# Causal attention of a fused kernel: one product of scores, probabilities turned on TensorE, four images in a turn

**Trace summary.** One profiled execution on the slowest core, in us unless ns is written; L12 is line 12 of the kernel. 1 busy time (PEld: TensorE's weight loads), 2 busy tenths in 40 slices (PEclk: granted clock), 3 DMA queues, 4 the chain that ended last, 5 costly groups with the idle time before them and its releaser, 6 DMA issues. The chain is left out here.

```text
span 1140.9 us, 29004 instructions
## 1 busy us (share of the span) xinstructions
PE 1034.0 (91%) x11331; PEld 681.5 (60%) x11331; DVE 668.3 (59%) x1874; ACT 582.7 (51%) x1335; POOL 513.2 (45%) x675
## 2 busy tenths in 40 slices
PE   5999989799979799999999987888888888999998
PEld 2677755477745467776767754554545544466665
DVE  3899834499846456565656653774655556333333
ACT  1676633377633465666666644453444322465553
POOL 4666556487474455554545356242000000364532
PEclk9999999799989899999999997897999997899999
DMA  6500000000000000000000000000000000000000
GB/s 125 96 5 2 2 2 2 1 1 3 1 2 2 1 1 1 2 2 1 1 2 1 2 1 1 2 2 1 1 1 2 1 1 1 1 16 9 9 15 16
DMA packets 28390, 9.72 MB, mean 9 GB/s; under 512 B 26529, under 2 KB 28256, under 8 KB 28256
## 3 DMA queue, kind: packets, MB, share of 16 engines
q1 hardware_dynamic: 25232, 6.95, 2.9%
q10 hardware_dynamic: 3024, 0.92, 0.4%
HBM read 6.29 MB, written 1.57 MB: 7 GB/s over the span
## 5 line engine op out<-in xcount | busy, mean ns | idle before, releaser
L1141 POOL TENSOR_TENSOR fa_e<-fa_e,fa_rc 128x1024 f32<-128x1024 f32 x64 | 120.6, 1895 | 142.2 <-DVE fa_rc L1364 142.2
L1298 ACT ACTIVATE fa_e<-bank,fa_nm 128x256 f32<-128x256 f32 x256 | 118.9, 500 | 0.0
L164 POOL TENSOR_TENSOR ln_v<-MV,eps 128x2 f32<-128x2 f32 (+3 forms) x81 | 16.4, 203 | 162.6 <-DVE MV L201 89.7
L137 PE MATMUL bank<-hT,e_w 96*64 96x512 f32 x384 | 89.4, 600 | 0.0
L2149 ACT ACTIVATE ex_G<-bank,e_b 128x512 f32<-128x512 f32 x96 | 64.5, 687 | 47.3 <-PE bank L137 44.6
L2221 DVE SCALAR_TENSOR_TENSOR X<-bank,ex_L,X 128x96 f32<-128x96 f32 x128 | 31.7, 311 | 91.5 <-PE bank L137 85.0
L1358 DVE TENSOR_REDUCE fa_nm<-bank 128x4 f32<-128x1024 f32 x64 | 75.5, 1220 | 14.5 <-PE bank L1167 14.5
L2052 POOL TENSOR_TENSOR ex_tmp<-e_b,ex_L 128x384 f32<-128x384 f32 x8 | 6.7, 835 | 170.6 <-DVE ex_L L2209 170.6
L1871 ACT ACTIVATE ca_e<-bank 128x768 f32<-128x768 f32 x48 | 38.9, 811 | 82.0 <-PE bank L1680 82.0
L1953 DVE TENSOR_REDUCE ca_z<-bank 128x2 f32<-128x256 f32 x96 | 48.9, 552 | 50.9 <-PE bank L1680 50.9
L137 PEld LDWEIGHTS bank<-e_w,ex_G 128*64 128x64 f32 x1536 | 67.2, 137 | 17.2 <-issue 10.5
(11 more groups left out here) (253 smaller groups left out, 2500.4 us busy)
## 6 DMA issues: line engine op xcount, KB each, us to landing
out_tokens<-X SPq DMA_DIRECT2D x8, 192.0 KB, 2.1
X<-in_x SPq DMA_DIRECT2D x14, 96.0 KB, 3.4
e_w<-in_L_ffn_w SPq DMA_DIRECT2D x2, 576.0 KB
bias0r<-in_L_conv_rpb_table ACTq DMA_DIRECT2D x16, 24.0 KB
m0w<-in_L_conv_mlp_w SPq DMA_DIRECT2D x2, 144.0 KB
m1w<-in_L_conv_w SPq DMA_DIRECT2D x2, 144.0 KB
f_w<-in_L_ffn_W SPq DMA_DIRECT2D x2, 142.5 KB
mixer<-in_mixer SPq DMA_DIRECT2D x1, 256.0 KB
```

Of the source, the lines that this page charges most:

```text
L137: last = pe.matmul(out[columns], weights[:, columns], moving, **flags)
L1141: pool.tensor_tensor(e, e, r.broadcast_to([P, 4, TOK]), ALU.mult).then_inc(s["nrm"], 1)
L1298: last = act.activation(E[v % 4][:, i, c, :], bank[b + i][:, c * TOK:(c + 1) * TOK], ACT.Exp, bias=NM[v % 4][:, i, c:c + 1], accum_out=SU[ ...
```

**Old kernel.**

- median of 3 runs: 1141.38 us (1140.48 to 1141.67)
- the profiled execution's own time: 1142.76 us
- its span in the trace: 1140.9 us
- mean granted TensorE clock: 0.958 of full speed
- busy share: PE / DVE / ACT / POOL: 91% / 59% / 51% / 45%
- causal exponentials (48, 811 ns each), first and last start: 774.8 and 971.5 us

**Reference program.**

```python
t = t + _L2_ffn_ref(_ln_t(t), ...)          # stage ahead ("bf" in the kernel)
k = (x @ Wk).reshape(B, H, T, hs)           # x = _ln_t(t); the same for q and v
wei = jnp.einsum('bhtd,bhsd->bhts', q, k) * C ** (-0.5)
wei = jnp.where(jnp.tril(jnp.ones((T, T), dtype=bool)), wei, -jnp.inf)
wei = jax.nn.softmax(wei, axis=-1)
out = jnp.einsum('bhts,bhsd->bhtd', wei, v).reshape(B, T, C)
t = t + out @ Wp + bp                       # this case ("ca")
t = t + _L3_ffn_ref(_ln_t(t), ...)          # experts behind it ("ex")
```

**Change tried.** Scores are formed once, with queries down the partitions, for all four images of one head (a step). VectorE takes the row maxima, ScalarE exponentiates with the maximum as bias and sums each row in the same instruction, two images times two halves an instruction each, VectorE inverts the sums, GpSimd multiplies. TensorE then turns the probabilities, twelve 128x128 blocks a step in three banks (5, 6, 7), which VectorE copies to ET, one of two buffers. The values of a step are formed two loop passes behind its scores. Warming matmuls in this stage are dropped. Of the six projections of a turn, three are moved out of PSUM by ScalarE and three by VectorE. In the experts, the first token and gate banks are 4 and 5 in place of 6 and 7. Cut to its core (`landed` waits for the copy of a bank):

```diff
-    Z = [sb(f"z{i}", [P, 2, P]) for i in range(2)]
+    NM = [sb(f"nm{i}", [P, NJ, 2]) for i in range(2)]
+    SU = [sb(f"su{i}", [P, NJ, 2]) for i in range(2)]
+    RC = [sb(f"rc{i}", [P, NJ, 2, 1]) for i in range(2)]
     E = [sb(f"e{i}", [P, NJ, 3 * P]) for i in range(2)]
-    T1 = sb("t1", [P, TOK])
-    T2 = sb("t2", [P, TOK])
-    rc = sb("rc", [P, TOK // 32, 1])
+    ET = [sb(f"et{i}", [P, FILLS, 4 * P]) for i in range(2)]
...
+        def norm(m, i):
+            t = 2 * m + i
+            pool.wait_ge(prev["mv"], min(-(-NJ * (t + 1) // GT), GROUPS))
+            normalise(pool, k, s, t, NJ, k.Y[m % 2][:, NJ * i:NJ * i + NJ, :], k.bp3, 2 * (m - 1), NJ * t)
+        def probabilities(u, p):
+            pool.wait_ge(s["rec"], 2 * u + p + 1)
+            images = slice(2 * p, 2 * p + 2)
+            for c in range(2):
+                e = E[u % 2][:, images, keys(c)]
+                last = pool.tensor_tensor(e, e, RC[u % 2][:, images, c, :].broadcast_to([P, 2, (c + 1) * P]), ALU.mult)
+            last.then_inc(s["nrm"], 1)
         run = nxt.gpsimd(pool)
         for t in V:
             last = pool.memset(t[:], 0.0)
         last.then_inc(s["init"], 1)
...
         yield
         pool.wait_ge(prev["T"], GROUPS)
-        for m in range(NG):
-            pool.wait_ge(prev["mv"], min(-(-8 * (m + 1) // GT), GROUPS))
-            normalise(pool, k, s, m, 2 * NJ, k.Y[m % 2][:], k.bp3, 2 * (m - 1), 2 * NJ * m)
+        for m in range(3):
+            for i in range(2):
+                norm(m, i)
+        for u in range(STEPS):
+            for p in range(2):
+                probabilities(u, p)
+            if u in (7, 8):
+                norm(3, u - 7)
+            if u == 15:
+                next(run)
...
-        def shifted(u, p, c):
-        def masked(p, mask):
-        def products(u):
...
+        def scores(u, p):
+            n, h = u // H3, u % H3
+            if u == 0:
+                pe.wait_ge(s["abe"], 6)
+                if p:
+                    pe.wait_ge(s["v"], 3)
+            elif h == 0 and p == 0:
+                pe.wait_ge(s["abe"], 6 + 3 * n)
+                pe.wait_ge(s["abd"], 3 * n)
+            after(pe, s["exp"], 2 * (u - 1) + p + 1)
             for c in range(2):
-        def maxima_t(u):
-        def values(step):
...
+                for j in range(2 * p, 2 * p + 2):
+                    pe.matmul(bank[j][:, keys(c)], A[n % 2][strip(j, D3), cols(h, c, c + 1)], B[n % 2][strip(j, D3), cols(h, 0, c + 1)],
+                              start=(c == 0), stop=False, skip_group_check=True)
+        def masks(p):
+            for j in range(2 * p, 2 * p + 2):
+                last = pe.matmul(bank[j][:].rearrange("p (a c) -> p a c", a=2)[:, :, 0:P], k.identb[:],
+                                 k.causal[:, None, :].broadcast_to([P, 2, P]), start=False, stop=True, skip_group_check=True)
+            last.then_inc(s["sc"], 1)
...
+            for b in range(4):
+                j, part = divmod(4 * f + b, 3)
+                last = pe.transpose(bank[5 + f][:, b * P:(b + 1) * P], E[u % 2][:, j, part * P:(part + 1) * P], k.ident[:])
+            last.then_inc(s["et"], 1)
...
+        for c in range(STEPS + 2):
+            n, h = c // H3, c % H3
+            m, fetch = n + 1, n + 1 < NG
+            if c == 0:
+                scores(0, 1)
+                masks(1)
+            elif c < STEPS:
+                scores(c, 0)
+                scores(c, 1)
+            if h == 4 and n >= 1:
+                pe.wait_ge(s["ote"], c - 2)
+                for f in range(FILLS):
+                    landed(c - 2, f)
+                if fetch:
+                    pe.wait_ge(s["abe"], 6 + 3 * n + 3)
+                    pe.wait_ge(s["abd"], 3 * n + 3)
+                out(n - 1)
+            if 1 <= c < STEPS:
+                masks(0)
+                masks(1)
+            after(pe, s["ote"], c - 2)
+            if h == 0 and fetch:
+                if c == 0:
+                    pe.wait_ge(s["v"], 3)
+                tokens(m, 0, 4)
+            elif h >= 3 and fetch:
+                if h == 4 and n >= 1:
+                    pe.wait_ge(s["oc"], NJ * (n - 1) + 1)
+                value_rows(m, h - 3, 4)
+            elif c == STEPS - 5:
+                next(run)
+            if 1 <= c <= STEPS:
+                for f in range(FILLS):
+                    turn(c - 1, f)
+            if h == 0 and fetch:
+                landed(c - 1, 0)
+                tokens(m, 1, 5)
+            elif h == 5 and n >= 1:
+                for half in range(2):
+                    landed(c - 1, 1 + half)
+                    out_t(n - 1, half)
+            elif h in (1, 2, 3) and fetch:
+                for i in range(2):
+                    landed(c - 1, i)
+                    project(m, 2 * (h - 1) + i, 5 + i)
+            elif c == STEPS - 4:
+                landed(c - 1, 0)
+                next(run)
+            if c >= 2:
+                values(c - 2)
...
-        def exps(u):
-        def tokens(m, i):
...
+        def exps(u, p):
+            act.wait_ge(s["nm"], 2 * u + p + 1)
+            after(act, s["et"], FILLS * (u - 1))
+            after(act, s["rec"], 2 * (u - 2) + p + 1)
+            for j in range(2 * p, 2 * p + 2):
+                for c in range(2):
+                    last = act.activation(E[u % 2][:, j, keys(c)], bank[j][:, keys(c)], ACT.Exp,
+                                          bias=NM[u % 2][:, j, c:c + 1], accum_out=SU[u % 2][:, j, c:c + 1])
+            last.then_inc(s["exp"], 1)
...
+        for c in range(STEPS + 1):
+            n, h = c // H3, c % H3
+            m, fetch = n + 1, n + 1 < NG
+            if h == 4 and n >= 1:
+                out(n - 1)
+            if c < STEPS:
+                exps(c, 0)
+            if h == 0 and fetch:
+                tokens(m, 0, 4)
+                tokens(m, 1, 5)
+            elif h >= 3 and fetch:
+                value_rows(m, h - 3, 4)
+            elif c == STEPS - 5:
+                next(run)
...
-        def maxima(u):
...
+        def maxima(u, p):
+            dve.wait_ge(s["sc"], 2 * u + p + 1)
+            after(dve, s["exp"], 2 * (u - 2) + p + 1)
+            images = slice(2 * p, 2 * p + 2)
             for c in range(2):
-                dst = Z[p][:, c, :].rearrange("p (j d) -> p j d", d=32)[:, 2 * p:2 * p + 2, D3]
-                last = dve.tensor_reduce(dst, k.banks[:, 2 * p:2 * p + 2, c * P:(2 * c + 1) * P], AX.X, ALU.max, negate=True)
+                last = dve.tensor_reduce(NM[u % 2][:, images, c], k.banks[:, images, keys(c)], AX.X, ALU.max, negate=True)
             last.then_inc(s["nm"], 1)
-        def shift(u):
-        def heads_out(step):
...
+        def turned_out(u, f):
+            dve.wait_ge(s["et"], FILLS * u + f + 1)
+            after(dve, s["av"], u - 1)
+            dve.tensor_copy(ET[u % 2][:, f, :], bank[5 + f][:]).then_inc(s["ete"], 1)
+        def inverse(u, p):
+            dve.wait_ge(s["exp"], 2 * u + p + 1)
+            after(dve, s["nrm"], 2 * (u - 2) + p + 1)
+            images = slice(2 * p, 2 * p + 2)
+            dve.reciprocal(RC[u % 2][:, images, :, 0], SU[u % 2][:, images, :]).then_inc(s["rec"], 1)
...
+        def project(m, q, b):
+            dve.wait_ge(s["ab"], 6 * m + q + 1)
+            after(dve, s["sc"], 2 * H3 * (m - 1))
+            g = 2 * (q % 3)
+            dst = (A if q < 3 else B)[m % 2][:].rearrange("p (t g) -> p g t", g=H3)[:, g:g + 2, :]
+            src = bank[b][:].rearrange("p (g t) -> p g t", g=2)
+            if q < 3:
+                dve.tensor_scalar(dst, src, k.rows3[:, 0:1], None, ALU.mult).then_inc(s["abd"], 1)
+            else:
+                dve.tensor_copy(dst, src).then_inc(s["abd"], 1)
...
-            dve.transpose(OT[n % 2][:, h * TOK:(h + 1) * TOK], T2[:]).then_inc(s["ote"], 1)
+            dve.tensor_copy(OT[n % 2][:, h * TOK:(h + 1) * TOK], bank[4][:, 0:TOK]).then_inc(s["ote"], 1)
...
+        for c in range(STEPS + 3):
+            n, h = c // H3, c % H3
+            m, fetch = n + 1, n + 1 < NG
+            if c >= 3:
+                heads_out(c - 3)
+            if c < STEPS:
+                maxima(c, 0)
+                if c == 0:
+                    yield
+                maxima(c, 1)
+            if 1 <= c <= STEPS:
+                for f in range(FILLS):
+                    turned_out(c - 1, f)
+            if c < STEPS:
+                inverse(c, 0)
+            if h in (1, 2, 3) and fetch:
+                project(m, 2 * (h - 1) + 1, 6)
+            elif h == 5 and n >= 1:
+                for half in range(2):
+                    residual(n - 1, half)
+            elif h in (0, 4) and n >= 2 and c < STEPS:
+                statistics(dve, k, s, 2 * (n - 2) + h // 4, 4)
+            if c < STEPS:
+                inverse(c, 1)
+            if c in (STEPS - 4, STEPS + 2):
```

More of the change, by code:

```diff
@@ L1612, in causal_attention @@
     NG = IMAGES // NJ
-    UN = 2 * H3
-    UNITS = NG * UN
+    STEPS = NG * H3
     R = TOK * H3
+    FILLS = 3
```

(251 more changed lines are left out.)

47 lines of the change are left out of this document (8 added, 39 removed).

**Outcome.** Faster: a run takes 2.7% less time than it did.

| | before | after |
|---|---|---|
| median | 1141.11 us (4 runs, 1140.48 to 1141.67) | 1110.6 us (4 runs, 1110.07 to 1111.21) |
| ratio, 95% interval | | 0.9733 [0.9716, 0.975] |
| profiled execution: own time, span | 1142.76, 1140.9 us | 1110.88, 1109.1 us |
| first causal mask starts | 766.23 us | 767.52 us |
| last output projection starts | 977.97 us | 946.20 us |

The change is 30.5 us faster. Times inside the stage are read from the two profiled executions, whose spans differ by 31.8 us. The rows on the mask and the projection locate the gain: the stage is 1.3 us late when it begins, and what follows the last output projection has the same length to 0.1 us. All of the gain, and 1.3 us more, lies between: 211.7 us became 178.7. The first view is the page of the kernel after, busy tenths and granted clock in slices of 27.7 us.

What follows compares the result with a forecast made beforehand. The prediction took a loop, twice a step, to bound causal attention; steps of 7.6 for 8.3 us save 17 us, about 5 come back, net 12: 1129 us, range 1108 to 1153.

Steps and rivals of the forecast that it cites:

- a loop, gone round twice a step: Old causal attention: scores, row maxima, their turning, the write into A and scores again set the pace, with no engine full.
- The two kinds of scores shared the array, so less goes than their counts say: Causal attention: dropping second scores frees less TensorE time than counted; with twelve transposes, 1.5 us a step, work stays about level.
- A step of about 7.1 us by TensorE's own order: New causal step: turns, two projections and values behind the third copy make the 6.6 us loop about 7.1 us.
- a loop of 6.6 us: New step: maxima 1.1, exponentials 3.6, other ScalarE work 0.5, scores and masks 0.9, hand-overs 0.5 us.
- 1.4 forecast: New causal attention: GpSimd needs 1.4 us for two images and keeps up.
- 7.6 forecast: New causal step with output projection included: 7.6 us, saving 0.7 x 24 = 17 us.
- 5.9/2 = 2.9 us a turn: Output projection in three steps: with its ScalarE copies about 4 us each time, 0.5 us a step.
- The old step at 8.3 us: Old causal attention: one head of four images costs about 8.3 us, from exponentials starting at 774.8 and ending at 972.
- a risk for the new kernel: TensorE, waiting without warming matmuls, gets the low clock: steps of 8.8 us, 1158 us; chance of slower 0.30.
- About 5 us given back at the end: Stage end: the deeper pipeline and two statistics moved behind the last residual cost about 5 us.

**Why the prediction was wrong in size and right in direction.**

The prediction was 12 us faster, 1129 us; measured were 30.5 us faster, 1110.6 us. A unit below is one head of two images in the old kernel, a step one head of four images in either.

**The main cause.** In the kernel before, each unit of the causal attention went round a chain: masks, row maxima, their turning on TensorE, their write by VectorE, and only then the next products of scores, 3.47 us where TensorE had little else to do, and twice a step. The change has one round a step, of 5.7 us where nothing else binds. With the write of the maxima taken off the chain alone, and all work kept, the old kernel took 1122.2 us, 18.7 less. With the second masks and the turning of the maxima left out as well it took 1108.6 us beside a kernel before at 1142.9 (ratio 0.9717, the change's 0.9733). These further 13.6 us are less TensorE work and a shorter chain in one, since the turning stood in the chain; which of the two earned them is not shown.

The totals agree, but not where they arise. By the starts of the masks in each trace (us):

| | before | change | write off the chain | masks and turning out too | more warming only |
|---|---|---|---|---|---|
| first two steps | 24.1 | 16.5 | 20.4 | 17.3 | 19.8 |
| next 20 steps | 161.1 | 142.8 | 148.3 | 134.5 | 160.6 |
| last step, and from there to the last output projection | 26.6 | 19.3 | 25.9 | 25.0 | 23.6 |

In the 20 steps the change gains 18.3 us; the write alone brings 12.8 there, both cuts 26.6. The other 14.8 us of the change lie at the two ends, where TensorE had the low clock in the old kernel. Warming matmuls alone brought 7.2 us there. How the 14.8 us divide between clock and chain is not shown.

**That a loop, gone round twice a step, sets the old kernel's pace, with no engine full,** was right, as the run with the write taken off it shows.

**"The two kinds of scores shared the array, so less goes than their counts say"** was right, and stronger: with the second scores left out a unit at full clock took 3.46 us, against 3.47. The Trainium skill says why, in TensorE: Matmul & The Clock Gate, Part 3, on packing small matmuls: those in distinct row groups of the array run concurrently. The trace agrees: from their start to the masks both kinds take 0.87 us, one kind alone 0.86.

**"A step of about 7.1 us by TensorE's own order", after a loop of 6.6 us,** is the step that failed. The 17 of the 20 steps without an output projection took 6.32 us on average: about 6.4 with two projections, 5.7 to 7.4 otherwise. For the 7.1 the prediction named no parts; in TensorE's order they are masks 0.4, all maxima 1.9, the first copy 0.7, two projections 1.8, values 0.8 and scores 0.9. The loop of 6.6 us, which binds where there are no projections, took 5.7 in the last step, where it can be read: the eight exponentials 3.3 in place of 3.6, scores and masks 1.3 in place of 0.9, and the two terms that no row supported, 0.5 for other ScalarE work between them and 0.5 for hand-overs, nearly nothing. GpSimd kept up as forecast: it took 1.61 us for two images (1.4 forecast), and TensorE waited for it 4.0 us over 20 steps. With the output projection included the mean was 7.18 us against 7.6 forecast, 10 us over 24 steps.

**The output projection at "5.9/2 = 2.9 us a turn"** was misread: 48 matmul records are one projection, not two. It takes 5.6 to 5.8 us in the new kernel. Its step took 11.2 to 12.1 us, against 6.3 for the others and against the forecast of about 4 us more than a plain step; in the old kernel it took 11.2 to 11.9, so these three steps gained nothing.

**The old step at 8.3 us** was taken from first to last exponential; by the masks it is 8.47. It was treated as if no part of it were clock. Windows of the first two steps and of the last stretch, with the granted clock in the third place from the end, of the old kernel and then of the new one:

```profile
766.23:790.28 24.05, 20.32 (x177) 10.21 (x176) 10.95 (x36) 8.84 (x9) 7.08 (x6) 0.65 0.00 1
...
951.39:977.97 26.58, 22.41 (x170) 11.69 (x166) 14.58 (x51) 7.30 (x10) 5.15 (x6) 0.61 0.00 1
```

```profile
767.52:784.06 16.54, 11.84 (x106) 7.77 (x105) 11.15 (x37) 9.46 (x36) 6.30 (x8) 0.79 0.01 1
...
926.88:946.20 19.32, 14.75 (x147) 8.81 (x145) 15.28 (x46) 10.62 (x40) 9.08 (x12) 1.00 0.01 2
```

Between them both kernels were granted 0.98. The prediction used the low clock only as a risk for the new kernel, priced at 1158 us, beyond the range of 1108 to 1153 us that it gave. It went the other way: over the stage the new one was granted 0.96, without warming matmuls, the old one 0.90. More warming matmuls alone made the old kernel 7.5 us faster. That these 7.5 us add to what the shorter chain brings is not shown.

**"About 5 us given back at the end"** did not come. From the last output projection to the end both kernels take 162.9 us, though the new one has two more statistics there, and from the masks of the last head to that projection the new one takes 13.6 us, the old one 16.9 at the low clock. With the values put one pass earlier the new kernel took 1113.5 us, no faster, so no cost of the deeper pipeline can be seen.

Of the gap of 18.5 us between forecast and result, then, about 10 are the new step, 5 the cost at the end that did not come, and the rest the old step taken 0.2 us too short (4 us over 24).

**What to carry to other kernels.**

Count how often a step goes round a chain of dependent instructions through two engines, and what each round costs from mask to mask, before counting work: here work that rode beside other work was free, and 77 us more of GpSimd did not set the step. ScalarE's exponentials, at twice their time, are now the longest link of the loop, but one round of 5.7 us is less than two of 3.47. Once the chain was cut, the next limit was TensorE's order in steps with projections and the new loop in the others, so forecast both limits for both kernels with the same view. And read the granted clock of the old kernel at the stage's two ends before taking its mean step as a baseline: here 14.8 of the stage's 33.0 us were won there.

**What the runs showed of the hardware.**

Leaving out matmuls can cost more than it saves. Without 192 matmul calls that had cost no time, TensorE's mean granted clock fell from 0.958 to 0.925 over the kernel, and from 1.00 to 0.60 in 860 to 890 us (a mean over stretches at 1.2 and at 2.4 GHz), and the kernel was 27 us slower. The busy share did not show it: it was 27.7 of 30 us there, since every matmul lasted longer (scores of one pair 1.65 us in place of 0.92). The eight warming matmuls that filled the first wait of the stage, and those behind them, moved the clock of 770 to 790 us from 0.57 to 1.00. The Trainium skill, in TensorE: Matmul & The Clock Gate, Part 1, puts it so: "the default state is throttled, and activity releases the throttle". The run with more warming matmuls agrees. In the run without the second scores the clock fell although the matmuls left out had run beside others and cost no time.

Repeating a matmul into the same bank did not ride along: in the new kernel the block of scores of four images went from 0.95 to 2.35 us when every call was issued twice.
